# Transposing down-projection units 22 and 23 by DMA in a fused attention and quantised-FFN kernel

## The chip, the cores and the metric

The kernel runs on the 8 cores of one Trainium2 chip. Each core takes one of the 8 batch elements with all the weights; the cores exchange nothing. The metric is the device time of the slowest core in microseconds (us), lower is better.

## The reference, cut to what matters

For each batch element `x` is (256, 1024). A first block adds `tanh(g_x)` times an autocorrelation attention (FFT correlation of the layer-normed `x` with the context, the 11 largest lags for each channel, softmax, weighted sum of shifted context rows). A second block is an FFN with 8-bit quantisation, and it is the part that the change touches:

```
def _quant_w(W):                      # one scale for each row of W
    ws = max(|W|, axis=1) / 127 ; Wq = clip(round(W / ws), -127, 127)
q, s = _quant_act(rmsnorm(layernorm(x)))
gate = einsum('td,id->ti', q, Wgq) * s * wsg.T       # D = 1024, I = 2752
up   = einsum('td,id->ti', q, Wuq) * s * wsu.T
h = silu(gate) * up
q2, s2 = _quant_act(h)
out = einsum('ti,di->td', q2, Wdq) * s2 * wsd.T
x = x + tanh(g_ffn) * out
```

`Wd` is (1024, 2752) in float32, so each row's scale needs its whole row, and the matmul needs `Wd` transposed, with the 2752 columns on the partitions.

## The kernel before, in words

The work on weights is cut into 30 units. Units 0 to 21 are 128 rows each of gate and up weights (the last is 64 and 64). Units 22 to 29 are 128 rows each of `Wd`, 2752 columns in float32 (1376 KB). Each unit goes through the same line of steps, on five instruction streams that are written out by hand and meet by semaphores:

- SP issues the load (`load`, L467 to L486) in the order of the list at L524. For down unit `u` the place is `WD_ROOM[u - 22]`: unit 22 lies in the room that later holds the rounded hidden values `q2_pairs` (room 0), unit 23 in `U_room` (room 1), units 24 to 26 in `raw`, 27 and 28 in the upper slots of `wT`, and unit 29 in room 1 again, once unit 23 has been read. So `load(29)` waits until unit 23's transposes are done (`raw_before`, L436).
- DVE takes each row's largest magnitude (L844) and its inverse (L850).
- POOL makes the scales (L546, L547) and rounds (L551 for gate and up, L555 for the first 1792 columns of a down unit). ACT rounds the other 960 columns (`round_down`, L667 to L673). The rounded integer sits in the low 16 bits of each float32 as a float16 with an offset (`low`).
- PE transposes blocks of 128x128 with an identity matrix into PSUM (`weights`, L1165 to L1183): 16 for a gate and up unit (L1175), 22 for a down unit (L1182). They go to four PSUM slots in turn (`slots`), 8 blocks to a slot, so a down unit takes three tiles.
- ACT empties each slot, takes the offset off and writes bfloat16 (`empty_slot`, L645 to L647): into `wT` for gate and up, into `wdT[:, unit, 22 blocks, 128]` for down.

In the gate stage PE does `gate_up(i)` for i = 0 to 21 (32 matmuls each, L1298, four banks of PSUM in turn), and between them transposes of later units. How far they go is set by `TRANSPOSED_BY[p]`, p = i // 2; `SCALED[p]` does so for DVE's maxima and the rounding. For each pair p, DVE multiplies the gate half by the token scales (L1029), ACT does SiLU (L796) and copies the up half out of the bank (L800), which frees it, and POOL multiplies the two (L631). On ACT a pair's part is: silus and copies, `round_down(SCALED[p-1])`, then `weights(TRANSPOSED_BY[p])`. In the list before, unit 22 is due in pair 6 and unit 23 in pair 10:

```
SCALED = [18, 20, 22, 23, 24, 25, 26, 27, 28, 28, 28]
TRANSPOSED_BY = [14, 16, 18, 20, 21, 22, 23, 23, 23, 23, 24]
```

After the last pair comes a hinge: DVE takes the tokens' largest hidden values (L1069, L1048, L1078), PE turns them (L1318), DVE makes the scales (L1083 to L1093), PE spreads them over the partitions (the "rb" matmul, L1322), and DVE scales and rounds the hidden values in six pieces (L1101, L1106). PE's own order there is: unit 23 (before the change), `down_scales(0)` (L1310), unit 24, L1318, unit 25, L1322, then the down matmuls (L1330) of the first two column pairs piece by piece, with units 26 and 27 between them, then the other two pairs with units 28 and 29 between. `down_pair_there(c)` holds PE until the two units of a pair are in `wdT`.

Of the kernel before, what the change touches and what calls it, by code (L numbers as in the profile page):

```python
# [8 lines left out]
BF16 = mybir.dt.bfloat16  # L9
F16 = mybir.dt.float16  # L10
ACT = mybir.ActivationFunctionType
# [6 lines left out]
P = 128  # L18
# [33 lines left out]
LAST_SPLIT = 7 * P  # L52
WT_SLOTS = 14
WDT_SLOTS = 6
WORK_BANKS = 4
T_SLOTS = 4

# [55 lines left out]
def tiles_of(u):  # L113

    if u < NI - 1:
        return [(0, NK), (NK, 2 * NK)]
    if u == NI - 1:
        return [(0, NK)]
    return [(a, min(a + NK, NI)) for a in range(0, NI, NK)]
# [8 lines left out]
for _u in range(UNITS):  # L128
    if _u == Q_AFTER:
        TRANSPOSED += [("q", t) for t in range(NT)]  # L130
    TRANSPOSED += [(_u, n) for n in range(len(tiles_of(_u)))]

PAIRS = NK // 2

# [27 lines left out]
def transposed_before(u, n):  # L162

    return TRANSPOSED.index((u, n))
# [1 line left out]


SCALED = [18, 20, 22, 23, 24, 25, 26, 27, 28, 28, 28]
TRANSPOSED_BY = [14, 16, 18, 20, 21, 22, 23, 23, 23, 23, 24]

ROUNDED = [(0, 0, 4), (0, 4, 8), (0, 8, 14), (0, 14, NI), (1, 0, 12), (1, 12, NI)]

# [6 lines left out]
def rounded_before(u):  # L179

    return 2 * u if u < NI else 2 * NI - 1 + u - NI


def program(nc, io, out):
    ctx = ExitStack()
    with ctx:
# [3 lines left out]
        def sem(name):  # L190
            return ctx.enter_context(nc.semaphore(name))
# [117 lines left out]
        gu_in = [sem(f"gu_in{n}") for n in range(GU_SLOTS)]  # L309
        wd_in = [sem(f"wd_in{n}") for n in range(WD_ROOMS)]  # L310
        wsu_in = sem("wsu_in")
        result_out = sem("result_out")
        bank_full = [sem(f"bank_full{n}") for n in range(WORK_BANKS)]
        bank_free = [sem(f"bank_free{n}") for n in range(WORK_BANKS)]
# [7 lines left out]
        max_inverse_done = sem("max_inverse_done")  # L322
        rounded_by_pool = sem("rounded_by_pool")
        rest_rounded = sem("rest_rounded")
        stats_done = sem("stats_done")
        mean_done = sem("mean_done")
        var_done = sem("var_done")
# [78 lines left out]
        def raw_wd(j):  # L406
# [8 lines left out]
            at = (room - 2) * I  # L415
            return raw[:, at:at + I]

        def raw_range(u):
            if u < NI:
                at = SLOT_OF[u] * 2 * D  # L420
                return at, at + (2 * D if u < NI - 1 else D)
            at = (WD_ROOM[u - NI] - 2) * I
            return at, at + I

        def raw_before(u):

            a0, a1 = raw_range(u)
            if u == NI + 1:
                return TRANSPOSED.index(("q", NT - 1)) + 1
            if u < NI:  # L430
                over = [v for v in range(u) if SLOT_OF[v] == SLOT_OF[u]]
            elif 2 <= WD_ROOM[u - NI] <= 4:
                over = [v for v in range(NI) if SLOT_OF[v] < 4 and raw_range(v)[0] < a1 and a0 < raw_range(v)[1]]
            else:
                over = [v for v in range(NI, u) if WD_ROOM[v - NI] == WD_ROOM[u - NI]]
            return transposed_before(over[-1], len(tiles_of(over[-1])) - 1) + 1 if over else 0  # L436

        def loads_before(u):
# [5 lines left out]
        def full(eng, *name):  # L444

            b, n = work_use(*name)
            eng.wait_ge(bank_full[b], n + 1)
            return work[:, b, :]
# [16 lines left out]
        @block.sync  # L465
        def _(sp):
            def load(u):  # L467
                if raw_before(u):

                    sp.wait_ge(slot_full, raw_before(u))  # L470
                if u < NI and SLOT_OF[u] >= 4 and not loads_before(u):

                    full(sp, "agg", 0, 1)
                if u < NI - 1:
                    sp.dma_start(raw_gu(u), io["wgu"][u]).then_inc(gu_in[SLOT_OF[u]], 16)
                elif u == NI - 1:
                    sp.dma_start(raw_gu(u)[:, 0, :], io["wgu_last"]).then_inc(gu_in[SLOT_OF[u]], 16)
                else:
                    j = u - NI
                    if WD_ROOM[j] == 0:  # L480

                        full(sp, "agg", 1, 1)
                    if WD_ROOM[j] > 4:

                        full(sp, "gu", WT_SLOTS - 1)
                    sp.dma_start(raw_wd(j), wd_d[j]).then_inc(wd_in[WD_ROOM[j]], 16)  # L486

            def swap_held(h):

                for i in range(2):  # L490
                    wait_emptied(sp, "u", h, i)
                last = ck[P - 1:P, 1, h * HALF:(h + 1) * HALF]
                for dst, src in ((US[h][64:P, 1], US[h][0:64, 0]), (US[h][1:64, 1], US[h][65:P, 0]),
                                 (US[h][0:1, 1, 1], US[h][64:65, 0, 1]),

                                 (US[h][0:1, 1, 0], last)):
                    sp.dma_start(dst, src).then_inc(u_swapped[h], 16)

            for h in range(2):
                c = slice(h * HALF, (h + 1) * HALF)  # L500
                sp.dma_start(ck[:, :, c], c_d[:, :, c]).then_inc(ctx_in[h], 16)
                if h == 0:
                    sp.dma_start(const[:, C_FWD:C_FWDS], io["const"][:, T_FWD:T_INV]).then_inc(fwd_in, 16)
                    for t in range(NT):
                        for half in range(2):
                            d = slice(half * HALF, (half + 1) * HALF)
                            sp.dma_start(xl[:, t, d], x_d[:, t, d]).then_inc(x_in[t][half], 16)
                    load(0)
                    load(1)
                    for at, first, end in ((C_IDENT, T_IDENT, T_HELD), (C_INV, T_INV, T_IDENT)):  # L510
                        sp.dma_start(const[:, at:at + end - first], io["const"][:, first:end]).then_inc(const_in, 16)
                    sp.wait_ge(held_table_copied, 1)
                    sp.dma_start(const[P - 1:P, C_FWDU:C_INV], io["const"][P - 1:P, T_HELD:T_END]).then_inc(held_table_in, 16)
            for n, name in enumerate(("g_x", "g_f")):
                sp.dma_start(gates[:, n:n + 1], io[name].partition_broadcast(P)).then_inc(gate_in, 16)
            for u in range(2, RMS_LOAD):
                load(u)
                if u == 4:
                    swap_held(0)
            swap_held(1)  # L520

            sp.wait_ge(u_swapped[1], 64)
            sp.dma_start(w_rms, io["w_rms"].partition_broadcast(P)).then_inc(rms_in, 16)
            for u in [*range(RMS_LOAD, DOWN_LOAD), NI, *range(DOWN_LOAD, NI), *range(NI + 1, UNITS)]:  # L524
                load(u)
                if u == NI + 3:

                    sp.wait_ge(row_scale_done, NI)
                    sp.dma_start(wsu_last[0:LAST, :], ws[LAST:P, NI - 1, 0:1]).then_inc(wsu_in, 16)
            tiles = [(j, 0, NT) for j in range(PAIRS - 1)] + [(PAIRS - 1, t, t + 1) for t in range(NT)]  # L530
            for n, (j, t0, t1) in enumerate(tiles):
                sp.wait_ge(out_done, n + 1)
                c = slice(j * 2 * P, (j + 1) * 2 * P)
                sp.dma_start(out_d[:, t0:t1, c], xl[:, t0:t1, c]).then_inc(result_out, 16)
            sp.wait_ge(result_out, 16 * len(tiles))
# [106 lines left out]
        def _(act):  # L642
# [6 lines left out]
            def weights(end):  # L649

                for u in range(done[0], end):
                    if WT_SLOTS <= u < NI:

                        b, n = work_use("gu", u - WT_SLOTS)
                        act.wait_ge(bank_full[b], n + 1)
                    j = u - NI
                    if j >= WDT_SLOTS:
                        b, n = work_use("down", (j - WDT_SLOTS) // 2)
                        act.wait_ge(bank_full[b], n + 1)
                    for n, (b0, b1) in enumerate(tiles_of(u)):  # L660
                        at = transposed_before(u, n)
                        dst = wT[:, u % WT_SLOTS, n] if u < NI else wdT[:, j % WDT_SLOTS, b0:b1, :]
                        empty_slot(at, dst, slots[:, at % T_SLOTS, 0:b1 - b0, :])
                done[0] = max(end, done[0])

            rounded = [NI]

# [158 lines left out]
        def _(dve):  # L826
# [265 lines left out]
                                  ALU.mult).then_inc(hidden_diag_done, 1)  # L1092
            link(dve.tensor_scalar(s2g, s2, tanhs[:, 1:2], None, ALU.mult), out_scale_done, 1)  # L1093

            scales = full(dve, "rb")[:, 0:L]
            for n, (t, g0, g1) in enumerate(ROUNDED):

# [48 lines left out]
        def _(pe):  # L1146
# [18 lines left out]
            def weights(end):  # L1165

                for u in range(done[0], end):
                    for n, (b0, b1) in enumerate(tiles_of(u)):
                        dst = slot(u, n)
                        for blk in range(b0, b1):  # L1170
# [163 lines left out]
            def down_pair_there(c):  # L1334
                use("down", c)
                u = NI + 2 * c + 1
                pe.wait_ge(slot_free, transposed_before(u, len(tiles_of(u)) - 1) + 1)

            weights(NI + 2 * ABREAST)
# [52 lines left out]
```

## Time and profile before

| | us |
|---|---|
| median of 3 runs | 213.56 (212.77 to 214.2) |
| the profiled execution, its own time | 211.18 |
| its span on the slowest core (core 7) | 209.4 |
| spans of the 8 cores | 207.7, 209.2, 196.3, 193.8, 205.1, 208.7, 206.5, 209.4 |
| busy on core 7: PE, DVE, POOL, ACT | 179.7, 157.7, 125.5, 117.5 |
| loads of down units, issue to landing (median) | 8.4 to 11.1 |

The profiled execution spends 1.8 us outside the span. PE is the busiest engine (86% of the span). The page of the profile has the share of each engine, of each line, a strip of 40 slices with the TensorE clock that was granted (tenths of full speed), and the chain of work that ended last.

### The profile page before, as it was taken

Reading aid. Unit: us, or ns where it says so; the run is one execution under the profiler, and the core shown is the slowest. Engines: PE = TensorE matmul, PEld = TensorE weight load, DVE = VectorE, ACT = ScalarE, POOL = GpSimd, SP = SyncE. Lnnn points to the kernel's source line nnn. Section 1 sums busy time; section 2 is a strip of 40 time slices with the busy share of each in tenths; the row PEclk is TensorE's granted clock in tenths of the full one; section 3 lists DMA queues with packets and bytes.
Section 4 is the critical chain, followed back from the end, with each engine's and each line's share of the span. In section 5 each row is a group of like instructions: output and inputs, shape, how many; then the busy total and the mean of one; then the engine's idle time right before and its main releaser. Section 6 shows DMA issues by size and latency. Waiting matters only on the chain.

```text
span 209.4 us, 3357 instructions; the slowest of 8 cores (193.8 to 209.4 us)
## 1 busy us (share of the span) xinstructions
PE 179.7 (86%) x1250; PEld 128.5 (61%) x1250; DVE 157.7 (75%) x229; ACT 117.5 (56%) x181; POOL 125.5 (60%) x159
## 2 busy tenths in 40 slices
PE   0654998299999989990798999999999987999993
PEld 0212945249645454460687888888888765777672
DVE  0679599996798765998976686799789758998032
ACT  2243548572263491046955989677885795362730
POOL 1015998299980489978699999975858300018300
PEclk9999698568888888888578888888888886789999
DMA  5996985933572629999999955970680070000302
GB/s 140 303 305 176 355 270 151 294 102 92 171 223 76 244 49 322 311 280 337 358 304 331 334 229 191 351 268 0 198 340 4 2 274 0 0 3 0 103 31 70
DMA packets 8098, 39.74 MB, mean 190 GB/s; under 512 B 1299, under 2 KB 2580, under 8 KB 4370
## 3 DMA queue, kind: packets, MB, share of 16 engines
q1 hardware_dynamic: 7922, 39.00, 57.0%
q10 hardware_dynamic: 160, 0.52, 1.0%
q8 instruction: 10, 0.16, 0.3%
q14 instruction: 6, 0.05, 0.1%
HBM read 36.90 MB, written 1.05 MB: 181 GB/s over the span
## 4 chain that ended last, share of the span: by engine, by line
PE 66%; DVE 12%; ACT 8%; DMA 7%; POOL 2%; issue 2%; SPq 1%; DVEq 0%; ACTq 0%; POOLq 0%
PE work L1298 21%; PE work L1330 11%; PE slots L1175 8%; PE work L1231 5%; PE work L1215 5%; DMA raw<-in_wgu 4%; PE slots L1182 4%; DMA xl<-in_x 3%; ACT region L647 3%; PE work L1189 3%; DVE am L844 2%; PE work L1247 2%; PE work L1240 2%; PE work L1243 2%; DVE region L913 2%
## 5 line engine op out<-in xcount | busy, mean ns | idle before, releaser
L844 DVE TENSOR_REDUCE am<-raw 128x2 f32<-128x2048 f32 (+1 forms) x19 | 45.4, 2390 | 5.6 <-DMA raw<-in_wgu 5.1
L647 ACT ACTIVATE wT<-slots 128x1024 bf16<-128x1024 f16 x43 | 40.8, 1028 | 13.3 <-PE slots L1175 13.3
L1298 PE MATMUL work<-region,wT 128*128 128x256 bf16 (+1 forms) x352 | 48.2, 305 | 0.0
L1298 PEld LDWEIGHTS work<-region,wT 128*128 128x128 bf16 (+1 forms) x352 | 37.9, 109 | 7.5 <-issue 0.3
L551 POOL TENSOR_SCALAR raw<-raw,rw 128x1024 f32<-128x1024 f32 x32 | 36.5, 1152 | 1.5
L546 POOL TENSOR_SCALAR rw<-ram 128x2 f32<-128x2 f32 (+1 forms) x30 | 6.7, 223 | 42.6 <-DVE ram L850 41.0
L647 ACT ACTIVATE region<-slots 128x1024 bf16<-128x1024 f16 (+1 forms) x26 | 22.7, 958 | 9.3 <-PE slots L1182 9.3
L1330 PE MATMUL work<-region 128*128 128x256 bf16 (+1 forms) x176 | 23.6, 292 | 1.3 <-DVE region L1106 1.3
L1189 PE MATMUL work<-region,const 128*128 128x512 f32 x28 | 15.4, 696 | 9.5 <-DVE region L861 9.5
L1175 PEld LDWEIGHTS slots<-ident,raw 128*128 128x128 f16 x256 | 18.2, 110 | 7.9 <-issue 6.9
L1330 PEld LDWEIGHTS work<-region 128*128 128x128 bf16 (+1 forms) x176 | 17.5, 103 | 7.7 <-issue 2.4
L1175 PE MATMUL slots<-ident,raw 128*128 128x128 f16 x256 | 19.7, 242 | 2.8 <-POOL raw L551 2.8
L844 DVE TENSOR_REDUCE am<-region 128x2 f32<-128x2048 f32 (+2 forms) x9 | 21.6, 2396 | 0.0
L685 ACT ACTIVATE region<-work 128x512 f32<-128x512 f32 x20 | 11.5, 596 | 14.6 <-PE work L1189 6.6
L796 ACT ACTIVATE region<-region,ws 128x256 f32<-128x256 f32 (+1 forms) x22 | 11.0, 501 | 15.2 <-DVE region L1029 14.9
L631 POOL TENSOR_TENSOR region<-region 128x256 f32<-128x256 f32 x20 | 14.6, 740 | 4.7 <-ACT region L800 4.6
L1189 PEld LDWEIGHTS work<-region,const 128*128 128x128 f32 x28 | 5.8, 224 | 16.6 <-issue 12.5
L1029 DVE TENSOR_TENSOR region<-work,region 128x512 f32<-128x512 f32 x10 | 6.9, 690 | 11.2 <-PE work L1298 11.2
L551 POOL TENSOR_SCALAR region<-region,rw 128x1024 f32<-128x1024 f32 x11 | 12.2, 1119 | 0.6
L588 POOL TENSOR_TENSOR region<-region 128x1024 f32<-128x1024 f32 x4 | 9.4, 2362 | 3.5 <-ACT region L685 3.5
L1110 DVE SCALAR_TENSOR_TENSOR region<-work,cols,const 128x256 f32<-128x256 f32 x8 | 3.6, 478 | 10.0 <-PE work L1330 9.8
L1231 PE MATMUL work<-region,const 128*128 128x512 f32 x16 | 10.0, 785 | 0.2 <-ACT region L685 0.2
(125 smaller groups left out, 293.7 us busy)
## 6 DMA issues: line engine op xcount, KB each, us to landing
raw<-in_wgu SPq DMA_DIRECT2D x16, 1024.0 KB, 9.2
region<-in_wgu SPq DMA_DIRECT2D x5, 1024.0 KB, 14.0
region<-in_wd SPq DMA_DIRECT2D x3, 1376.0 KB, 11.1
raw<-in_wd SPq DMA_DIRECT2D x3, 1376.0 KB, 8.4
wT<-in_wd SPq DMA_DIRECT2D x2, 1376.0 KB, 9.9
region<-in_ctx SPq DMA_DIRECT2D x2, 512.0 KB, 9.2
xl<-in_x SPq DMA_DIRECT2D x4, 256.0 KB, 6.9
out<-xl SPq DMA_DIRECT2D x3, 256.0 KB, 2.2
```

The lines of the kernel that those rows point to most:

```text
L551: pool.tensor_scalar(raw_gu(u)[:, g, :], raw_gu(u)[:, g, :], rw[:, u, g:g + 1], LOW_MAGIC, ALU.mult, ALU.add).then_inc(rounded_by_pool, 1)
L631: pool.tensor_tensor(hidden_unit(i), hidden_unit(i), gs[p % 2][:, i % 2, :], ALU.mult).then_inc(hidden_done, 1)
L647: act.activation(out_ap, src, ACT.Copy, bias=-HALF_MAGIC).then_inc(slot_free, 1)
L685: act.activation(out_ap, full(act, *name), ACT.Copy).then_inc(freed(*name), 1)
L796: act.activation(t, t, ACT.Silu, scale=ws[0:n, i, 0:1]).then_inc(silu_done, 1)
L844: dve.tensor_reduce(am[:, u, 0:n], src, AX_X, ALU.max, apply_absolute_value=True).then_inc(row_max_done, 1)
L1175: mm = pe.transpose(dst[:, blk - b0, :], low(src), ident16[:, :])
L1189: filled(pe.matmul(use(name, h, i), table(first, i), src[:, i, :], start=True, stop=True), name, h, i)
L1215: mm = pe.matmul(bank[:, n, :], PT[:, kind, eo, n * P:(n + 1) * P], table(C_INV, 2 * kind + eo), start=(kind == 0), stop=(kind == 1))
L1231: filled(pe.matmul(use("wf", h, i), table(C_FWD, i % 2), WT[:, i // 2, :], start=True, stop=True), "wf", h, i)
L1298: mm = pe.matmul(bank[0:n, g * L:(g + 1) * L], w, qT[:, k, :], start=(k == 0), stop=(k == NK - 1))
L1330: mm = pe.matmul(work[:, b, t * 2 * P:(t + 1) * 2 * P], q2_pairs[0:n, i // 2, t * P:(t + 1) * P, i % 2], wdT[0:n, at:at + 2, i, :], start= ...
```

## The change

Units 22 and 23 are no longer transposed by PE. ACT reads each rounded unit in one instruction over all 2752 columns, takes the offset off and writes bfloat16 over the first half of the same room (`narrow_down`). SP then issues one DMA transpose for each unit from there into `wdT`, ahead of `load(29)`, and waits for the second one before that load. DVE waits for the first one ahead of the rounding of the hidden values, which overwrites unit 22's room, and PE waits for both ahead of the first down matmul. The place of the two units on ACT is pair 7 and pair 10 (`TRANSPOSED_BY`); PE has nothing for them.

```diff
+TURNED_BY_DMA = (NI, NI + 1)
...
-    TRANSPOSED += [(_u, n) for n in range(len(tiles_of(_u)))]
+    if _u not in TURNED_BY_DMA:
+        TRANSPOSED += [(_u, n) for n in range(len(tiles_of(_u)))]
...
-TRANSPOSED_BY = [14, 16, 18, 20, 21, 22, 23, 23, 23, 23, 24]
+TRANSPOSED_BY = [14, 16, 18, 20, 21, 22, 22, 23, 23, 24, 24]
...
+        def narrow_wd(j):
+            return raw_wd(j).bitcast(BF16)[:, 0:NI * P]
...
-                over = [v for v in range(NI, u) if WD_ROOM[v - NI] == WD_ROOM[u - NI]]
+                over = [v for v in range(NI, u) if v not in TURNED_BY_DMA and WD_ROOM[v - NI] == WD_ROOM[u - NI]]
...
+                if u == UNITS - 1:
+                    for n, v in enumerate(TURNED_BY_DMA):
+                        sp.wait_ge(narrowed, n + 1)
+                        sp.dma_start_transpose(wdT[:, v - NI, :, :], narrow_wd(v - NI)).then_inc(wd_turned[n], 16)
+                    sp.wait_ge(wd_turned[-1], 16)
                 load(u)
...
             def weights(end):                      # ACT
                 for u in range(done[0], end):
+                    if u in TURNED_BY_DMA:
+                        narrow_down(u)
+                        continue
...
+            def narrow_down(u):
+                act.wait_ge(rounded_by_pool, rounded_before(u) + 1)
+                act.wait_ge(rest_rounded, u - NI + 1)
+                act.activation(raw_wd(u - NI).bitcast(BF16)[:, 0:I], low(raw_wd(u - NI)), ACT.Copy,
+                               bias=-HALF_MAGIC).then_inc(narrowed, 1)
...
+            dve.wait_ge(wd_turned[0], 16)
             scales = full(dve, "rb")[:, 0:L]
...
             def weights(end):                      # PE
                 for u in range(done[0], end):
+                    if u in TURNED_BY_DMA:
+                        continue
...
             def down_pair_there(c):
                 use("down", c)
                 u = NI + 2 * c + 1
+                if u in TURNED_BY_DMA:
+                    for turned in wd_turned:
+                        pe.wait_ge(turned, 16)
+                    return
                 pe.wait_ge(slot_free, transposed_before(u, len(tiles_of(u)) - 1) + 1)
```

## Rows read from the trace of the kernel before

**Rows 1.** The page: span, the granted-clock strip, the busiest engine

```profile
span 209.4 us, 3357 instructions; the slowest of 8 cores (193.8 to 209.4 us)
...
PE 179.7 (86%) x1250; PEld 128.5 (61%) x1250; DVE 157.7 (75%) x229; ACT 117.5 (56%) x181; POOL 125.5 (60%) x159
...
PEclk9999698568888888888578888888888886789999
```

**Rows 2.** The chain that ended last, core 7: start us, us, engine, tile, line

```profile
142.17 4.20 PE work L1298 x32
146.37 1.56 PE slots L1182 x22
147.93 17.04 PE work L1298 x128
...
165.45 0.51 ACT region L796
165.96 0.99 ACT wT L673
166.95 2.51 ACT region L647 x3
169.46 0.48 ACT const L685
169.94 1.82 ACT region L647 x2
...
171.80 0.69 PE slots L1182 x6
172.49 0.76 PE work L1322 x2
...
174.55 1.77 PE work L1330 x8
176.32 2.34 PE slots L1182 x22
...
183.81 1.67 PE slots L1182 x22
```

**Rows 3.** Timeline of DVE: pair 9's gate product, and unit 29's maxima

```profile
160.27 2.27 DVE L1056 TENSOR_REDUCE region<-region 128x256 f32<-128x2048 f32 x1
162.45 0.68 DVE L1029 TENSOR_TENSOR region<-work,region 128x512 f32<-128x512 f32 x1
...
187.19 3.00 DVE L844 TENSOR_REDUCE am<-region 128x1 f32<-128x2752 f32 x1
```

**Rows 4.** Timeline of ACT in pairs 7 and 8 (start us, us)

```profile
154.89 1.12 ACT L673 ACTIVATE raw<-raw,rw 128x960 f32<-128x960 f32 x1
157.26 0.51 ACT L796 ACTIVATE region<-region,ws 128x256 f32<-128x256 f32 x1 [1.25 <-DVE region L1029]
157.68 0.48 ACT L800 ACTIVATE region<-work,ws 128x256 f32<-128x256 f32 x1
...
158.44 0.48 ACT L800 ACTIVATE region<-work,ws 128x256 f32<-128x256 f32 x1
```

**Rows 5.** Groups of ACT instructions by form: busy us, mean ns of one

```profile
L796 ACT ACTIVATE region<-region,ws 128x256 f32<-128x256 f32 x21 | 10.5, 501 | 14.9 <-DVE region L1029 14.9
...
L775 ACT ACTIVATE region<-region,cols 128x1024 f32<-128x1024 f32 x2 | 2.2, 1142 | 1.6 <-DVE cols L1015 1.6
L673 ACT ACTIVATE wT<-wT,rw 128x960 f32<-128x960 f32 x2 | 2.2, 1089 | 0.5 <-POOL rw L546 0.5
```

**Rows 6.** Unit 29's load: timeline of SP, and its us to landing

```profile
166.67 0.33 SPq L486 DMA_DIRECT2D region<-in_wd  x1
...
DMA to landing us min/median/max: 6.7/6.7/6.7
```

**Rows 7.** Windows: length, busy PE, PEld, DVE, ACT, POOL, clock, DMA share, GB/s

```profile
166.70:173.40 6.70, 5.88 (x50) 3.82 (x50) 3.91 (x12) 6.70 (x10) 0.00 (x0) 0.81 0.59 215
```

**Rows 8.** DMA issues by line: size, us to landing

```profile
region<-region ACTq DMA_DIRECT2D x2, 256.0 KB, 3.6
```

**Rows 9.** Windows around the hinge, core 7, same columns

```profile
165.00:170.00 5.00, 5.00 (x52) 3.80 (x52) 3.63 (x5) 4.76 (x8) 0.65 (x1) 0.81 0.29 86
170.00:174.70 4.70, 2.72 (x25) 1.65 (x23) 2.98 (x10) 4.70 (x6) 0.00 (x0) 0.81 0.53 215
174.80:178.00 3.20, 3.20 (x26) 2.75 (x24) 3.13 (x5) 0.94 (x2) 0.00 (x0) 0.50 0.00 0
```

**Rows 10.** Windows on core 6 over the same part of its own run

```profile
174.00:178.00 4.00, 4.00 (x38) 3.30 (x36) 3.93 (x5) 2.64 (x3) 0.00 (x0) 0.81 0.00 0
```

**Rows 11.** SP's small transfers in the attention part: ns min/median/max

```profile
L497 SPq DMA_DIRECT2D region<-region x8: 518/753/1673, 31.2 to 57.7; - x8
```

More of the change, by code:

```diff
@@ L311, in program @@
         wsu_in = sem("wsu_in")
+        wd_turned = [sem(f"wd_turned{n}") for n in range(len(TURNED_BY_DMA))]
         result_out = sem("result_out")
@@ L324, in program @@
         rest_rounded = sem("rest_rounded")
+        narrowed = sem("narrowed")
         stats_done = sem("stats_done")
```

## The prediction

> **What bounds the kernel now.** I read the page first: PE is busy 86% of core 7's span [rows 1], which says only that PE is the candidate. The chain of work that ended last says where. From 142.17 to 164.97 it is PE alone, with nothing between its pieces: 32 gate matmuls, the 22 transposes of unit 22 (1.56 us at 146.37), then 128 gate matmuls in one run [rows 2]. The reader is to see that no wait stands between these lines, so in the gate stage an instruction taken off PE is time taken off, as long as no other engine is right behind. After 165 the chain changes hands: SiLU of the last pair, ACT's rounding (L673, unit 27), the emptying of unit 23's three slots (L647 x3, 2.51 us), L685, two more slots, and only then PE's last six transposes of unit 25 and the rb matmul at 172.49, which lets DVE round and the down matmuls begin at 174.55 [rows 2]. In this hinge ACT is the bound, and PE has time over. From 174.55 on PE is in the chain again almost throughout.
>
> **The change part by part.**
>
> *Unit 22 off PE, in the gate stage: -1.56 us.* The 22 transposes at 146.37 go [rows 2]. Whether all of it comes through depends on what is late next. DVE at pair 9: L1056 ends at 162.54 and L1029 starts at 162.45 with no idle time, so DVE works back to back there [rows 3]; but that run starts from a pair whose matmuls also come 1.56 us earlier, and the last pair's PE end (164.97) is later than DVE's end of that work, so it moves too. ACT does the new instruction for unit 22 one pair later than it emptied the slots before. Its slot in pair 7 is after L673 (154.89 + 1.12, so 156.01 before, 154.45 now); the new instruction (2.5 us, below) ends near 157.0. Pair 8's first SiLU would have started at 157.26 - 1.56 = 155.7, so it is 1.3 us late [rows 4]. Its copies free the banks of units 16 and 17, at 157.68 + 0.48 - 1.56 + 1.3 = 157.9 and at 158.66; PE wants these for units 20 and 21, at 147.93 + 6 x 2.13 - 1.56 = 159.15 and 161.28 [rows 2, 4]. So 1.2 us are left: hidden. Cost if that cover went: at most the 1.3 us.
>
> *Unit 23 off PE, in the hinge: 0.* Its 22 transposes stand behind unit 21's matmuls, at 164.9, where ACT bounds. PE then waits on ACT to empty unit 24's slots for the last two tiles of unit 25, as now. The number of tiles between them is unchanged (four slots in turn), so PE's wait moves with ACT's chain and not with PE's load.
>
> *ACT: one instruction for three.* ACT's emptying of unit 23 is on the chain: 2.51 us for 2752 columns in three instructions [rows 2]. The new one reads the same 2752 from SBUF. No row shows that shape. Nearest: 960 columns from SBUF take 1089 ns and 256 take 501 ns, so 0.84 ns for each further column, and 1.09 + 1792 x 0.84 = 2.6 us alone; in the chain, where L673 counts 0.99, it is 2.5 [rows 2, 5]. Low end: the slope from 960 to 1024 columns is about the same, (1142 - 1089)/64 = 0.83, so I allow -0.3 for the overlap of starts. High end: without taking any fixed part off, 2752 x 1142/1024 = 3.1 us, +0.5. I take 0, as the nearest rows give 2.5 against 2.51. Unit 22's instruction costs nothing (above).
>
> *The two DMA transposes: 0, with little to spare.* Unit 22's starts near 157.0, and the first who needs it is DVE's rounding at 173.3 - 1.56: over 14 us of cover. Unit 23's is the one that counts. It can start when ACT has done unit 23, that is where L685 starts now: 169.46. The first down matmul starts at 174.55. Both hang on the same ACT chain, so the cover is their distance, 5.09 us, whatever the shift [rows 2]. The transfer moves 128 x 2816 x 2 bytes = 704 KB. No row shows a DMA transpose. Price from the nearest row: unit 29's load, alone on the queue, issued at 166.67 and landed 6.7 us later, in which the DMA engines were busy 0.59 x 6.7 = 3.95 us, so 2.75 us are fixed and 1376 KB cost 3.95 [rows 6, 7]. For 704 KB: 2.75 + 3.95 x 704/1376 = 4.8 us. The low end is the 3.6 us of a 256 KB transfer within SBUF; the high end is that row scaled by size, 3.6 x 704/256 = 9.9 us [rows 8]. I take 4.8, as it is the row nearest in size. With a tenth for the two semaphore steps, 4.9 of the 5.09 us: just hidden. Every us above is a us lost, one for one, since PE stands at `down_pair_there(0)` with all down matmuls, and units 26 to 29, queued behind it.
>
> The Trainium skill speaks on both sides of this price, and no row here shows a transpose to decide it. "Advanced Engine Details and Errata", section "X-Bar Transpose (TRN2)", expects 350 to 400 GB/s, as fast as a plain transfer; by that the 0.72 MB would take an estimated 2 us of moving, like the sum above. "VectorE: DVE Perf Modes", section "The three transpose paths", gives 1309 ns for one 128x128 block by DMA; if the 22 blocks each paid that, it would be an estimated 28.8 us and the wait would be some 24 us.
>
> *SP's queue.* Behind the new waits stand `load(29)` and the stores. Load 29 is issued at 166.67 now; it would go out at about 167.9 + 4.9 = 172.8, land 6.7 us later at 179.5, and be needed at 187.19 - 1.56 = 185.6 [rows 3, 6]: 6 us of cover. The first store is far later. POOL's queue is not touched.
>
> *DVE's and PE's new waits on unit 22:* passed long before, 0.
>
> *PE's clock at the hinge: +0.3.* PE is busy all of 165 to 170, then 2.72 of 4.7 us, and then the granted clock falls from 0.81 to 0.50 (1.2 GHz) for 174.8 to 178 [rows 9]. There 8 matmuls take 1.77 us and 22 transposes 2.34, where the other level gives 8 x 17.04/128 = 1.07 and 1.67 [rows 2]: a low stretch over this work costs 1.4 us, and it is in the time before. Taking unit 23's 22 transposes out makes PE slack from about 166 on, earlier against the rest. If the fall comes earlier too, the last six transposes and the rb matmul (0.69 + 0.76) run at the low level, +0.9 at 0.81/0.50; if it doesn't move, 0; on core 6 the same work had no fall at all [rows 10], which here would give 1.4 back. I take +0.3.
>
> *Sum:* -1.56 + 0 + 0 + 0 + 0.3 = -1.3 us. On the profiled execution, 211.18 - 1.3 = 209.9 (span 208.1). The median of the runs shown is 213.56, 2.4 above that execution; the difference laid on it gives **212.3 us**, 0.6% less. A measurement of this kernel tells about 1% (2.1 us) from no change, so this would read as the same.
>
> **The rivals.**
>
> *A, slower: the transpose is late.* Place: PE's wait at the first down matmul. Price: its duration less 5.0 us. It decides from 5.0 us; from 6.3 us it eats the whole gain. For it: two-byte elements turned across partitions need not run at the rate of 11-KB rows read in order, and the row within SBUF is the slow one [rows 8]. At half the rate above it takes 2.75 + 4.04 = 6.8 us, so 212.3 + 1.8 = 214.1; at the high end, 9.9, it is 212.3 + 4.9 = 217.2. Against: the DMA engines are idle then, and nothing shares them. Load 29 stays hidden up to a transpose of 11 us.
>
> *B, much slower: a transpose pays block by block.* If each of the 22 blocks costs what a small SP transfer costs its queue, 0.753 us median [rows 11], it takes 16.6 us and PE waits 11.6: 223.9. It is the mechanism of the per-block figure of the Trainium skill, "VectorE: DVE Perf Modes", "The three transpose paths". Against: it is one instruction a unit, not 22.
>
> *C, no gain in the gate stage:* ACT's unit 22 in pair 7, or DVE's pair 9, holds PE's banks back, and the 1.56 goes. 212.3 + 1.6 = 213.9. For it: DVE without idle time at 162.5 [rows 3]. Against: the 1.2 us left above.
>
> *D, more gain:* the fewer idle edges shift the low-clock stretch off the work, as on core 6 [rows 10]: 212.3 - 0.3 - 1.4 = 210.6.
>
> *E, the change doesn't do what it says* is not among them: the diff takes 44 transposes off PE, whatever else follows.
>
> **How the numbers follow.** Forecast 0.45 (its own range 211.2 to 213.3: ACT -0.3 to +0.5, clock 0 to +0.9 around the term taken, and some 0.3 for the measurement), A 0.22, B 0.06, C 0.12, D 0.15. The range reaches from just under D, 210.4, to A's high end, 217.2; left out are B and the ends of A and D, some 0.15. Faster by over 1% (under 211.4): D and 0.08 of the forecast, 0.23. Slower by over 1% (over 215.7): B and 0.12 of A, 0.18. Within 1%: 0.59.
>
> **What would show it right or wrong.** The gate stage: the chain without L1182 x22 before unit 14's matmuls, and pairs 8 to 10 starting 1.5 us earlier against pair 5. ACT: two instructions of about 2.6 us. The hinge: the first L1330 about 5.1 us after ACT's second narrowing ends, with DVE L1106 as what it waited for. If instead PE waits for the DMA there, A or B holds, and the distance from that ACT instruction is its price. The clock strip: where it falls to 0.50, and whether the rb matmul takes 0.76 or 1.2 us. Load 29: issued near 173 with DVE never waiting for it. The forecast is wrong if PE waits for the transpose by more than 1 us, or if the gate stage keeps its length.

## The result and the profile after

The changed kernel takes 211.29 us (median of 9 runs, 210.01 to 212.48) against 212.99 (9 runs, 212.68 to 214.2): ratio 0.9925, interval 0.9898 to 0.9952, so 1.7 us less: clear of no change, and under 1%. The profiled execution has a span of 209.7 us on core 3, whose granted clock was 0.81 from 180 us to its end; core 7 of the profile before stood at 0.99 to 1.00 from 190 us on. So spans don't compare, and stages do. From here on a stage is compared only between cores that show the same granted clock in it.

The chain that ended last on core 3 (start us, us, engine, tile, line), against [rows 2]:

```profile
141.20 21.14 PE work L1328 x160
...
163.23 1.08 ACT wT L699
164.31 2.38 ACT region L689
166.70 0.48 ACT const L711
167.18 1.82 ACT region L663 x2
...
169.05 0.96 PE slots L1212 x6
170.01 1.17 PE work L1352 x2
...
172.51 1.89 PE work L1360 x8
174.40 2.13 PE slots L1212 x22
176.52 5.15 PE work L1360 x36
```

The 160 gate matmuls of units 12 to 21 (16 for each unit, 352 in all, and not the 32 for each that the description of the kernel gives) are now one run; the 22 transposes that stood between 32 and 128 of them are gone. L689 is ACT's new instruction for unit 23, in the place of L647 x3. The first down matmul still waits for DVE. The last six transposes and the rb matmul take 0.96 and 1.17 us, against 0.69 and 0.76. Windows of this core (length, busy PE, PEld, DVE, ACT, POOL, granted clock, DMA share, GB/s) say why, beside [rows 9]:

```profile
166.60:169.00 2.40, 1.69 (x18) 1.31 (x18) 1.57 (x7) 2.40 (x5) 0.00 (x0) 0.80 0.47 90
169.00:175.60 6.60, 5.20 (x30) 3.68 (x31) 4.29 (x8) 3.51 (x5) 0.00 (x0) 0.50 0.60 141
```

The fall to 0.50 comes before the rb matmul, where it came after it. Cores 0, 1, 3 and 7 look like this. Cores 2, 4, 5 and 6 have another chain; here core 6's:

```profile
144.08 21.14 PE work L1328 x160
...
167.19 2.40 ACT region L689
...
169.61 5.17 DMA region<-region
174.78 0.14 issue
174.91 1.21 PE work L1360 x8
176.13 1.56 PE slots L1212 x22
```

There the first down matmul waits for the DMA transpose of unit 23, 5.17 us after ACT. How late that is against DVE, PE's timeline shows by what ended its idle time, first on core 6, then on core 3:

```profile
174.91 1.21 PE L1360 MATMUL work<-region 128*128 128x256 bf16 x8 [1.55 <-DMA region<-region]
```

```profile
172.51 1.89 PE L1360 MATMUL work<-region 128*128 128x256 bf16 x8 [1.35 <-DVE region L1134]
```

Idle 1.55 us by the DMA, 1.35 by DVE: the transfer is 0.2 us late there. The window over this transfer, with the same columns, shows what it asked of the DMA engines:

```profile
169.60:174.80 5.20, 3.03 (x26) 1.95 (x26) 2.92 (x10) 5.20 (x7) 0.00 (x0) 0.81 0.72 139
```

The engines were busy 0.72 x 5.20 = 3.7 us with 704 KB. Unit 29's load before took 0.59 x 6.70 = 3.95 us for 1376 KB [rows 7], so a byte of the transpose cost nearly twice as much of their time. The timelines of ACT and of SP on core 3:

```profile
152.95 2.49 ACT L689 ACTIVATE region<-region 128x2752 bf16<-128x2752 f16 x1
...
164.22 2.48 ACT L689 ACTIVATE region<-region 128x2752 bf16<-128x2752 f16 x1
```

```profile
155.46 14.76 SPq L538 DMA_TRANSPOSE region<-region  x2
172.03 0.34 SPq L495 DMA_DIRECT2D region<-in_wd  x1
```

The two ACT instructions take 2.5 us each, and `load(29)` goes out at 172.03, 9.7 us after the gate matmuls' end, where the prediction had 9.4; no DVE instruction waits for it.

The stages of all eight cores, read off the timelines (us; gate: end of unit 21's transposes to end of the gate matmuls; hinge: from there to the first down matmul):

| | gate | hinge | first 8 down matmuls |
|---|---|---|---|
| before, six cores at 0.81 in the gate stage | 22.79 to 22.80 | 9.58 to 9.60 | 1.23 to 1.89 |
| before, cores 2 and 3 at full clock | 20.07 | 9.95 | 1.23, 1.89 |
| after, 2, 4, 5, 6 (DMA ends the wait) | 21.12 to 21.13 | 9.70 to 9.84 | 1.21 |
| after, 0, 1, 3, 7 (DVE ends it, clock 0.50) | 21.12 to 21.13 | 10.04 to 10.18 | 1.89 |

In the experiments the number of cores at 0.81 and near full clock changed from execution to execution (the kernel before took 198 to 200 us with all eight cores above 0.9, and 207 to 218 us otherwise), so medians over both can't settle a few per cent.

### The profile page after: what moved, and what is told of

The parts are those of the page before. It is cut to its first block, busy times and chain, and to the rows that moved or that the text cites. A ratio compares the mean times of both kernels' runs of the same rounds, so it can differ in the third digit from the quotient of the medians.

```text
span 209.7 us, 3268 instructions; the slowest of 8 cores (204.5 to 209.7 us)
## 1 busy us (share of the span) xinstructions
PE 175.8 (84%) x1206; PEld 124.5 (59%) x1206; DVE 158.4 (76%) x229; ACT 117.6 (56%) x177; POOL 126.5 (60%) x159
## 4 chain that ended last, share of the span: by engine, by line
PE 64%; DVE 15%; DMA 8%; ACT 6%; issue 3%; POOL 2%; SPq 1%; DVEq 0%; POOLq 0%; ACTq 0%
PE work L1328 21%; PE work L1360 12%; PE slots L1205 7%; PE work L1261 5%; DMA raw<-in_wgu 4%; PE work L1245 4%; PE slots L1212 4%; DMA xl<-in_x 4%; DVE am L870 2%; PE work L1277 2%; PE work L1273 2%; PE work L1270 2%; DVE region L939 2%; PE work L1254 1%; ACT region L689 1%
## 5 line engine op out<-in xcount | busy, mean ns | idle before, releaser
L567 POOL TENSOR_SCALAR raw<-raw,rw 128x1024 f32<-128x1024 f32 x32 | 37.3, 1175 | 1.5
L1360 PE MATMUL work<-region 128*128 128x256 bf16 (+1 forms) x176 | 25.8, 310 | 1.3 <-DVE region L1134 1.3
L1360 PEld LDWEIGHTS work<-region 128*128 128x128 bf16 (+1 forms) x176 | 18.5, 109 | 9.3 <-issue 2.8
L663 ACT ACTIVATE region<-slots 128x1024 bf16<-128x1024 f16 (+1 forms) x20 | 17.5, 959 | 10.5 <-PE slots L1212 10.5
L1219 PE MATMUL work<-region,const 128*128 128x512 f32 x28 | 14.3, 655 | 10.7 <-DVE region L887 10.7
L1205 PEld LDWEIGHTS slots<-ident,raw 128*128 128x128 f16 x256 | 17.3, 106 | 7.7 <-issue 6.7
L1205 PE MATMUL slots<-ident,raw 128*128 128x128 f16 x256 | 18.6, 235 | 2.8 <-POOL raw L567 2.8
L647 POOL TENSOR_TENSOR region<-region 128x256 f32<-128x256 f32 x20 | 14.5, 739 | 3.0 <-ACT region L826 2.9
L1261 PE MATMUL work<-region,const 128*128 128x512 f32 x16 | 9.8, 766 | 0.2 <-ACT region L711 0.2
```

Of the source, the lines that this page charges most:

```text
L567: pool.tensor_scalar(raw_gu(u)[:, g, :], raw_gu(u)[:, g, :], rw[:, u, g:g + 1], LOW_MAGIC, ALU.mult, ALU.add).then_inc(rounded_by_pool, 1)
L647: pool.tensor_tensor(hidden_unit(i), hidden_unit(i), gs[p % 2][:, i % 2, :], ALU.mult).then_inc(hidden_done, 1)
L663: act.activation(out_ap, src, ACT.Copy, bias=-HALF_MAGIC).then_inc(slot_free, 1)
L1205: mm = pe.transpose(dst[:, blk - b0, :], low(src), ident16[:, :])
L1219: filled(pe.matmul(use(name, h, i), table(first, i), src[:, i, :], start=True, stop=True), name, h, i)
L1261: filled(pe.matmul(use("wf", h, i), table(C_FWD, i % 2), WT[:, i // 2, :], start=True, stop=True), "wf", h, i)
```

## The experiments

All kernels below differ from the changed one by a few lines. Their medians are given for what they are; the verdicts rest on stages at one clock.

**Each unit alone.** `only22`: unit 23 back on PE.

```diff
-TURNED_BY_DMA = (NI, NI + 1)
+TURNED_BY_DMA = (NI + 0,)
-TRANSPOSED_BY = [14, 16, 18, 20, 21, 22, 22, 23, 23, 24, 24]
+TRANSPOSED_BY = [14, 16, 18, 20, 21, 22, 22, 23, 23, 23, 24]
```

> Only unit 22 is transposed by DMA; unit 23 is transposed by TensorE in the hinge, as in the kernel before. My theory: all that the change gained is unit 22's transposes out of the gate stage (1.66 us off the stretch from unit 12's matmuls to the end of unit 21's, in the two traces), and unit 23's part gained nothing. So this one is at least as fast as the changed kernel: 0.990 to 0.993 of before, about 211.2 us on the 212.99 of before, gate stretch 21.1 us, hinge (end of the gate matmuls to the first down matmul) 9.6 us as before. Rival: unit 23's part carries its share of the gain; then this run is at 0.996 or above.

Measured on the six cores at 0.81: gate 21.12 to 21.13, hinge 9.62 to 9.63. This is the whole gain of the gate stage and the hinge of before; unit 23's part adds nothing to the gain, and with it the hinge is 0.1 to 0.6 us longer. The medians, 208.07 us against 208.63, are a ratio of 0.997 and not the 0.990 to 0.993 expected; as they mix clocks, they don't decide it. On the two cores at full clock (2 and 3) the gate stage takes 20.65 to 20.66 us, against 20.07 before: there the gate stage loses 0.6 us, and with a hinge of 9.63 to 9.65 against 9.95 it is 0.3 us in all.

`only23`: unit 22 back on PE, in pair 6, `TURNED_BY_DMA = (NI + 1,)`, and without DVE's wait for unit 22's transfer.

> Only unit 23 is transposed by DMA; unit 22 stays on TensorE in the gate stage. My theory: no gain, 1.000 to 1.003 of before (213.0 to 213.6 us); the gate stretch keeps its 22.8 us, and the hinge is 9.7 to 10.2 us against 9.57, either because the first down matmul waits for the DMA (5.3 us after ACT's instruction) or because TensorE's granted clock falls before the rb matmul. Rival: taking 22 transposes off TensorE in the hinge gains too; then 0.996 or below.

Gate 22.79 to 22.80 on the six cores at 0.81, hinge 9.86 to 10.68, where 10.2 was the most expected: no gain and a loss of 0.3 to 1.1. The median was 211.9 against 208.63. Seven of eight cores waited for the DMA, six of them longer (1.70 to 2.10 us idle) than in the changed kernel (1.55 to 1.68), and core 2 for 1.50. The chain on core 0:

```profile
165.57 2.40 ACT region L687
...
167.98 6.16 DMA region<-region
174.14 0.14 issue
174.27 1.87 PE work L1357 x8
```

6.16 us for the same transfer that took 5.17; on the six cores whose chain has it, it is 5.33 to 6.16. It held SP's queue for 3.34 and 3.46 us on cores 4 and 5, and for 3.99 to 4.18 on the other six. Here it is the kernel's first DMA transpose, and in the changed kernel the second, but that alone doesn't make it slower: in `only22`, where it is the first too, it held the queue for 3.33 to 3.48 us on six cores, and for 4.08 and 4.15 on two. What makes some of them slower is open.

**The price of a transpose.** `twice` issues unit 22's again, right ahead of unit 23's, and DVE and PE wait for it as well:

```diff
+                        if n == 1:
+                            sp.wait_ge(wd_turned[0], 16)
+                            sp.dma_start_transpose(wdT[:, 0, :, :], narrow_wd(0)).then_inc(wd_turned[0], 16)
                         sp.dma_start_transpose(wdT[:, v - NI, :, :], narrow_wd(v - NI)).then_inc(wd_turned[n], 16)
```

> As the changed kernel, but unit 22's DMA transpose is issued a second time, right ahead of unit 23's, to the same place. My theory: the DMA is at the edge of the chain already (the first down matmul stood 5.3 us behind ACT's instruction on cores 2, 4, 5 and 6 and waited for the DMA there), so the second transfer delays the down stage by its own moving time, about 3 us, and the kernel takes 3 us more than the changed one: 1.007 of before, 214.3 us, every core's chain going through the DMA. Rival 1: a transpose is paid in full each, 5.2 us more: 216.5. Rival 2: the DMA has a real cover of 2 us or more: under 1 us more than the changed kernel.

The hinge was 13.24 to 13.49 us on all eight cores, all through the DMA: 3.5 to 3.7 us more than the 9.70 to 9.84 of the cores where the DMA ended the wait before. Core 6's SP timeline, and its chain:

```profile
150.79 4.31 SPq L540 DMA_TRANSPOSE region<-region  x1
162.05 3.36 SPq L539 DMA_TRANSPOSE region<-region  x1
165.45 3.41 SPq L540 DMA_TRANSPOSE region<-region  x1
170.83 0.35 SPq L495 DMA_DIRECT2D region<-in_wd  x1
```

```profile
159.64 2.40 ACT region L690
...
162.05 3.36 SPq L539
...
165.45 5.36 DMA region<-region
170.82 0.14 issue
170.95 1.86 PE work L1361 x8
```

The second and third transposes hold SP's queue 3.4 to 3.6 us on the eight cores, and the last lands 1.8 to 2.0 us after it lets go. The extra one costs its queue time and no more, and all of it arrives on the chain: the cover in the changed kernel was spent. Between my theory (3) and rival 1 (5.2) the measured 3.5 is nearer the theory.

**ACT's place for unit 23.** `early23` puts it in pair 8, and `early23b` is the same kernel once more.

```diff
-TRANSPOSED_BY = [14, 16, 18, 20, 21, 22, 22, 23, 23, 24, 24]
+TRANSPOSED_BY = [14, 16, 18, 20, 21, 22, 22, 23, 24, 24, 24]
```

> As the changed kernel, but ACT does unit 23's instruction in pair 8, where it stood idle for 2.58 us, and not in pair 10, where it is on the chain. My theory: the hinge loses ACT's 2.4 us and the wait for the DMA; next comes DVE's chain of scales, which is ready 6.6 us after the gate matmuls end, so the first down matmul comes 8.6 to 9.1 us after them, against 9.7 to 10.2: 1.1 us less than the changed kernel, 0.987 of before, 210.2 us. Rival: something else ends last in the hinge (TensorE's transposes of unit 25, or the granted clock falling earlier, which takes it back): within 0.4 us of the changed kernel.

> The kernel of early23 once more, since its profiled execution ran at a granted clock near full speed, where the stages are bound by other engines (hinge 10.6 us there, with the rb matmul 8.6 us after the gate matmuls, and the DMA landed long before). At the 0.81 clock my theory says that the first down matmul comes 8.6 to 9.1 us after the gate matmuls end, against 9.7 to 10.2 in the changed kernel; the rival says within 0.4 us of it.

The first profile had all cores near full clock, with a hinge of 10.6 to 11.6 us, so it says nothing of the number at 0.81. In the second, cores 4 and 5 were at 0.81 and had 8.84 us, inside the expected 8.6 to 9.1; the chain then goes through DVE's scales to the rb matmul:

```profile
162.83 0.61 DVE region L1115 x2
...
163.49 0.83 PE work L1350 x2
...
165.65 1.23 PE work L1358 x8
```

So at 0.81 ACT and the DMA do end the hinge of the changed kernel, and 0.9 us was to be had where the clock doesn't fall. Medians: 206.77 against 208.63, and 207.26 against 210.07. At full clock it is a loss: the two executions of `early23` with all eight cores above 0.9 took 200.69 and 201.27 us, against 197.96 to 199.24 for three of the kernel before, a ratio of 1.0125 (interval 1.0038 to 1.0211).

**More units.** `more28` is early23 with unit 28 by DMA as well (and `weights(UNITS - 1)` ahead of the last `down_scale` on ACT), `more26` is early23 with units 26 and 27, `more` has all. For a unit past 23, SP issues after `load(29)`:

```diff
+                            sp.wait_ge(narrowed, n + 1)
+                            if v - NI >= WDT_SLOTS:
+                                full(sp, "down", (v - NI - WDT_SLOTS) // 2)
+                            sp.dma_start_transpose(wdT[:, (v - NI) % WDT_SLOTS, :, :], narrow_wd(v - NI)).then_inc(wd_turned[n], 16)
```

> early23, and unit 28 transposed by DMA too (ACT's instruction right after its rounding, the DMA once the first down bank is full). My theory: the last part of the down stage is bound by TensorE, so the 22 transposes that go there (half of the 3.41 us of 44) come off the end in full: 1.7 us less than early23, with the DMA hidden, as it lands 5.3 us after ACT's instruction and unit 28's column pair is needed about 8 us after it. Rival: the matmuls of the last pair wait for the DMA or for ACT, and the gain is under 0.5 us.

> early23, and units 26 and 27 transposed by DMA too. 44 transposes go from the first part of the down stage, where TensorE and DVE's rounding of the hidden values run side by side. My theory: DVE's rounding then ends last, 10.7 us after the first piece, and TensorE gains only the 1.2 to 1.3 us that the sixth piece waits for it now, not the 3.3 us of the transposes. Rival 1: the whole 3.3 us. Rival 2: the pauses make the granted clock fall in this part, and nothing is gained.

> Units 22, 23, 26, 27 and 28 by DMA, 23 in pair 8: the three together. My theory: the parts add, as they lie in different stages: 1.1 (hinge) + 1.7 + 1.2 = 4.0 us less than the changed kernel, 0.974 of before. Rival: the later parts take back what the earlier ones give (the wait for units 28 and 29, whose rounding by DVE, POOL and ACT isn't earlier by as much), and it is no better than more28.

The down stage (first to last down matmul) on cores at 0.81 throughout, without a fall at its start: early23b 32.77 to 32.80; more28 31.04 to 31.06, so 1.73 less, as expected; more26 30.93 to 30.95, 1.85 less, more than the 1.2 expected and less than rival 1's 3.3; more 31.96 to 32.09, only 0.7 to 0.8 less. There the parts don't add. Core 6 of `more`, timeline of PE and windows around it:

```profile
169.85 13.88 PE L1366 MATMUL work<-region 128*128 128x256 bf16 x94 [0.37 <-DVE region L1140]
185.88 2.65 PE L1218 MATMUL slots<-ident,region 128*128 128x128 f16 x22 [2.15 <-POOL region L576]
```

```profile
184.00:185.90 1.90, 0.03 (x1) 0.06 (x2) 1.69 (x4) 1.90 (x5) 1.80 (x3) 0.77 0.00 0
185.90:188.50 2.60, 2.60 (x23) 2.29 (x23) 0.56 (x2) 1.70 (x3) 2.29 (x2) 0.50 1.03 195
```

With less to do PE reaches unit 29 before POOL has rounded it, stands 2.15 us, and comes back at 0.50, where the 22 transposes take 2.65 us and not 1.74. The rival I had written down holds. Medians: more28 203.77, more26 207.73 and more 209.17, against 210.07.

**At full clock.** `changed` is the changed kernel itself; `pair6` has unit 22's instruction in pair 6 again; `best` is more28 with that; `late28` is best with unit 23 in pair 10. The list in `pair6`:

```diff
-TRANSPOSED_BY = [14, 16, 18, 20, 21, 22, 22, 23, 23, 24, 24]
+TRANSPOSED_BY = [14, 16, 18, 20, 21, 22, 23, 23, 23, 24, 24]
```

> The changed kernel itself, beside the next three, for its stages on this chip. At the 0.81 clock: gate stretch (end of unit 21's transposes to end of the gate matmuls) 21.1 us, hinge 9.7 to 10.2. On cores near full speed, which the first call showed for the same place of unit 22's instruction: gate stretch 20.6 to 20.7 against 20.07 before.

> The changed kernel with ACT's instruction for unit 22 in pair 6, where the three emptyings stood before the change, and not in pair 7. My theory: at full clock the gate stretch grew by 0.6 us because ACT's 2.4 us in pair 7 hold back the copies that free the banks of units 16 and 17 (TensorE waits 1.2 to 1.4 us twice for L824 there); so in pair 6 it is 20.1 us or less at full clock, and 21.1 as in the changed kernel at 0.81, where that wait was hidden. Rival: at full clock DVE's maxima bound the stage whatever ACT does, and the 20.6 us stay.

> more28 with unit 22 in pair 6: unit 22's instruction in pair 6, unit 23's in pair 8, unit 28 by DMA. At 0.81: gate stretch 21.1, hinge 8.8, down stage 31.0, so 2.6 to 2.9 us less than the changed kernel and 0.98 to 0.985 of before. At full clock unit 23's instruction in pair 8 still stands before pair 9's SiLU: hinge 10.7 or more against 9.95 before. If the rival for unit 22 holds it is the same as more28.

> As best, but unit 23's instruction in pair 10 as in the changed kernel. At 0.81 it is 0.9 to 1.2 us slower than best (hinge 9.7 to 10.2 against 8.8); on cores near full clock my theory is that it is the faster one, since pair 8 and 9 have no ACT time over there: hinge plus gate stretch at least 0.5 us below best. Rival: pair 8 costs nothing at full clock either, and best is ahead on every core.

In `changed`, cores 4 to 7 (0.81) have a gate stage of 21.13 us and a hinge of 9.75 to 10.18. Cores 0 to 3 (full clock) have 20.64 to 20.75 for the gate, against 20.07 before, and 9.72 to 10.89 for the hinge, against 9.95. The reason is seen in PE's timeline of two cores at full clock, first core 3 of the kernel before, then core 2 of early23b, which has unit 22 in the same place as the changed kernel:

```profile
135.66 7.16 PE L1298 MATMUL work<-region,wT 128*128 128x256 bf16 x64
143.67 7.28 PE L1298 MATMUL work<-region,wT 128*128 128x256 bf16 x64 [0.85 <-ACT region L800]
```

```profile
131.12 10.64 PE L1326 MATMUL work<-region,wT 128*128 128x256 bf16 x96
143.20 3.67 PE L1326 MATMUL work<-region,wT 128*128 128x256 bf16 x32 [1.44 <-ACT region L824]
148.10 3.79 PE L1326 MATMUL work<-region,wT 128*128 128x256 bf16 x32 [1.23 <-ACT region L824]
```

At full clock PE already waits for ACT's copies. Taking transposes away lengthens that wait, and the second wait, 1.23 us, is behind ACT's L687 in pair 7. In `pair6` the gate stage is 19.93 to 19.95 on five cores, as expected, so that cause holds; but of the 1.51 us that the transposes took on core 3 before, only 0.1 us is gained, as PE now waits 2.18 us for ACT. On its cores 0, 2 and 5 it is 21.60 to 21.61, which I had not expected. PE's timeline of core 0 and of core 3, and the windows of core 0 before and after the pause:

```profile
143.44 8.95 PE L1326 MATMUL work<-region,wT 128*128 128x256 bf16 x64 [2.18 <-ACT region L824]
```

```profile
145.56 7.28 PE L1326 MATMUL work<-region,wT 128*128 128x256 bf16 x64 [2.18 <-ACT region L824]
```

```profile
136.00:139.00 3.00, 3.00 (x30) 2.70 (x28) 3.00 (x2) 2.77 (x7) 2.74 (x5) 1.00 0.93 367
139.00:142.00 3.00, 2.26 (x21) 1.78 (x19) 2.97 (x4) 3.00 (x5) 2.74 (x6) 1.00 1.04 431
142.00:145.00 3.00, 1.56 (x10) 1.19 (x11) 2.96 (x4) 3.00 (x8) 2.83 (x3) 0.81 0.96 166
145.00:148.00 3.00, 3.00 (x19) 2.20 (x18) 2.97 (x3) 2.63 (x6) 2.77 (x4) 0.62 0.79 170
```

The granted clock falls on core 0, and the next 64 matmuls take 8.95 us. Core 3 had the same pause, its granted clock stays at 1.00 from 142 to 151 us, and they take 7.28. `best` at 0.81 (cores 4 and 5) has 21.13, 8.84 to 8.85 and 31.06, 2.6 us or more below the changed kernel's cores. At full clock, on cores without the fall in the gate stage, gate plus hinge is 30.6 to 31.2 in best and 30.6 to 30.9 in late28: the 0.5 us that I expected between them isn't there. Before, it is 20.07 + 9.95 = 30.0. Cores 0 and 6 of best, with the fall in the gate stage, have 21.61 and a hinge of 8.34, where 10.7 or more was expected at full clock; their sum is 30.0 too. That late28 is the slower one at 0.81 stayed untested: its profile has no core at 0.81.

Unit 28 by DMA doesn't pay at full clock either. The down stage is 29.16 and 29.65 us on the two cores near full clock before; with unit 28 it is 28.7 to 29.0 on some cores and 30.2 to 30.5 on others (three of six in best, five of eight in late28). There PE waits for unit 29's rounding, and its 22 transposes run at 0.50 (they take 1.5 us at full clock). Core 3 of best:

```profile
182.08 2.64 PE L1218 MATMUL slots<-ident,region 128*128 128x128 f16 x22 [2.63 <-POOL region L576]
```

Medians: changed 208.84, pair6 209.18, best 205.7, late28 205.14, before 210.09. At 0.81 the stages show best ahead of the changed kernel; that late28 is ahead of it rests on the medians alone, without an interval. With all eight cores above 0.9 the kernel before took 197.96 to 199.74 us in five executions, only22 198.86 in its one, late28 199.19 and 200.62, more28 201.53 and 201.56, pair6 201.71 and 204.26. None of the changes is shown to gain there.

## Why the prediction was right, and where it was not

The forecast was 1.3 us less, 0.6%; measured is 1.7, 0.75%. The forecast time was 212.3 us and the measured one 211.29; 0.6 us of the distance is the kernel before, whose median is 212.99 over nine executions and not 213.56. By its steps:

- *Unit 22 off PE, -1.56:* right, 1.67 us on every core at 0.81 (22.80 to 21.13), and only22 has it alone. The slack for PE's banks that I worked out held there. It was read from a core at 0.81 only: at full clock the same step is +0.6, and rival C is what happens. In both profiles of the result the slowest core was one at 0.81 there.
- *Unit 23 off PE, 0:* right, only22 and only23. Where the clock doesn't fall the rb matmul starts 7.34 us after the gate matmuls, against 7.46 before, and those 0.1 us are ACT's (next line).
- *ACT, 2.5 us for 2.51:* right, 2.48 to 2.49 alone and 2.38 to 2.40 in the chain.
- *The DMA transposes, hidden by 0.2 us:* the term was undersized. Unit 23's lands 5.17 to 5.31 us after ACT on the four cores that wait for it, and PE goes on 0.14 later, so 5.3 to 5.45 and not 4.9 in all, while the cover was 5.09. The step "just hidden" therefore failed on four cores of eight, though by little: PE stood 1.55 to 1.68 us where DVE's own wait gives 1.35, so 0.2 to 0.3 us. That the sum came so near is luck: its parts were both wrong and cancelled. The engines were busy 3.7 us and not the 2.0 that the load's rate gives, and the rest was 1.4 us and not 2.75. So rival A was right about the rate, which was about half, and wrong in adding it to 2.75 us; its price, the duration less 5.0, is what came, only at 5.2 to 5.3 us and not at 6.8 or 9.9. `twice` shows the one-for-one cost. Rival B is out: 22 blocks in 3.4 us of queue time. Of the Trainium skill's two rules, "Advanced Engine Details and Errata", "X-Bar Transpose (TRN2)" (as fast as a plain transfer, 350 to 400 GB/s) was too fast for this transfer: 0.72 MB in 3.4 us of queue time is 212 GB/s, and over the window to its landing 139. "VectorE: DVE Perf Modes", "The three transpose paths" (1309 ns a block) doesn't add up over blocks: 3.4 / 22 is 155 ns.
- *PE's clock, +0.3:* the direction was right on four cores (rb matmul 1.17 for 0.76, hinge +0.4 to +0.6). On the other four there was no fall in the hinge: it is 9.70 to 9.84, and the first 8 matmuls take 1.21 us, where [rows 2] has 1.77. The 22 transposes behind them take 1.56 on core 6, where [rows 2] has 2.34; on core 5 the clock fell for them (2.24 in the chain). So forecast and rival D both occurred, core by core.
- *The whole stretch:* from the end of unit 21's transposes to the 36 down matmuls behind unit 26's transposes, the timelines give 36.2 to 36.4 us before on the five cores with the fall, and 35.3 after on the four with it: 0.9 to 1.1 less. Without a fall it is 35.1 before (core 6) and 33.5 to 33.6 after (cores 2, 4 and 6): 1.5 to 1.6 less. The forecast's 1.3 lies between. Behind this stretch the cores of one kernel differ by up to 2.4 us, so what makes up the 0.4 us between 1.3 and 1.7 is not shown; it is inside the interval too.
- *SP's queue and load 29:* right, issued at 172.03 on core 3, 0.3 us later against the gate matmuls than forecast, and DVE did not wait.

## What to carry to other kernels

Take an operation off an engine where the chain of waits shows it back to back with that engine's own work; where the chain runs over the engine's partner, as in this hinge, moving it gains nothing and can start a wait elsewhere. Work out the slack of the next engine at each clock level that the cores show, since a kernel that is bound by TensorE at 0.81 can be bound by ScalarE at full clock, and a change that gains 1.7 us at the one can lose at the other. When the price of an unmeasured transfer is put together from two terms, check each against a trace afterwards: here both were off and only their sum was near. When several such gains lie one behind the other, the later ones run into the next late thing (here unit 29's rounding), so try them one by one.

## What the runs showed of the hardware

- A DMA transpose of 704 KB within SBUF (unit 23's in the changed kernel) landed 5.2 to 5.3 us after its release. Such a transpose held SP's queue for 3.3 to 3.6 us in most cases; one more ahead of it cost 3.5 us. It kept the DMA engines busy 3.7 us, about as long as a plain load of 1376 KB (3.95). Some are slower, for a reason that is open: 3.9 to 4.3 us of queue, and up to 6.16 us to landing (only23, core 0).
- ACT reads 2752 float16 with a stride of two elements and writes bfloat16 into the same bytes in 2.48 us, slightly less than the 2.6 worked out from its instructions of 256 and 960 columns.
- The same pause can end differently: after 2.18 us of idle time in pair6, core 0 showed a granted clock of 0.81 and then 0.62, core 3 stayed at 1.00, and their next 64 matmuls came out 1.67 us apart.
